# One stage with an order per engine for loading, retention and feed-forward, in a six-layer decoder kernel

### What is the reference?

```python
def channel_group_norm(x, gamma, beta, num_groups):      # mean and variance over T and the 16 channels of a group
    xt = x.transpose(0, 2, 1).reshape(B, g, D // g, T)
    xn = (xt - xt.mean((2, 3))) / sqrt(xt.var((2, 3)) + eps)
    ...
def _L0_attn_ref(x, ...):
    residual = x
    xn = channel_group_norm(x, norm_g, norm_b, 16)
    q, k, v = l2_normalize(xn @ qw.T), l2_normalize(xn @ kw.T), xn @ vw.T    # norms over all 256 columns
    sim = einsum('bhnd,bhmd->bhnm', qh, kh) / sqrt(dh) * dmask               # dmask: gamma_h ** (n - m), causal; 16 heads of 16
    x = residual + einsum('bhnm,bhmd->bhnd', sim, vh) @ ow.T + ob
    residual = x
    xn = channel_group_norm(x, ffn_norm_g, ffn_norm_b, 16)
    return residual + silu(xn @ w1.T + b1) @ w2.T + b2
x = x + _L0_attn_ref(_layernorm(x), ...)
```

### What was edited?

The three stages become one, `front_stage`, in which each engine has a list of its own. A digit after a step is its chunk, block or half block; `-` and `+` after it mean the block before and after, and `!4` the trip in which alone it stands.

```diff
-    # one group norm for both batch entries, at the end of load_stage and of retention_stage
+        gn1, gn2 = GroupNorm(nc, R, ctx, "gn1", R.t["gn1"]), GroupNorm(nc, R, ctx, "gn2", R.t["gn2"])   # gather, mix, variance, take_root, finish (b)
+        xg = [sb("xg0", KD * BLK), R.t["bw2"][:, 0:KD * BLK]]          # two, one in the room of a later weight
+        vp, vd = [sb(f"v{n}", 2 * VP) for n in range(2)], ...          # VP = D + DH, zeroed once on GpSimd
+        a = [sb("a0", 4 * 512), R.t["bw1"]]
+        ktok, rq, ynew: two each
 key copies (DVE before, ACT after)
-                    for par in range(2):
-                        ins = nc.vector.tensor_scalar(kp[par][:, :], kt[:, :], W["parity"][:, par:par + 1], None, ALU.mult)
+                    for par in range(2):
+                        ins = nc.scalar.activation(kp[par] ..., ps[:, 2:4, :], ACT.Copy, scale=W["parity"][:, par:par + 1])
 value copies (DVE)
-                    for par in range(2):
-                        nc.vector.scalar_tensor_tensor(vp[b][par][:, :], vps, rk[:, 0:1], W["col_parity"][:, par * D:(par + 1) * D], ALU.mult, ALU.mult)
+                    nc.vector.tensor_scalar(
+                        vp[b][:, :].rearrange("p (h w) -> p h w", h=2)[:, :, 0:D].rearrange("p h (q g e) -> p h q g e", g=2, e=DH)[:, :, :, 0, :],
+                        vps.rearrange("p (q h e) -> p h q e", h=2, e=DH), rk[:, 0:1], None, ALU.mult)
 query norms
-                    16 matmuls of qsq with ones
+                    nc.gpsimd.tensor_tensor(qss[:, :], qsq[:, 0:BLK], qsq[:, BLK:2 * BLK], ALU.add)   # then 4 matmuls of qss
 residual (GpSimd)
-                    nc.gpsimd.tensor_tensor(R.y[:, tokens(i, s)], ynew[:, :], R.rows[:, :], ALU.add)   # R.x + R.y later, in ffn_stage
+                    nc.gpsimd.tensor_tensor(x, x, R.rows[:, :].unsqueeze(1).to_broadcast([P, SUB, D]), ALU.add)
+                    nc.gpsimd.tensor_tensor(x, x, ynew[n % 2][:, :], ALU.add)
 state
-                    state times "keep" for each block
+                    first chunk of a batch entry writes the state, no state matmuls there; last chunk makes no update
 transfers (SyncE)
-            load_named(R, A, sp, R.third, R.s_w)             # in retention_stage, bw1 and bw2 among them
+            load_named(R, A, sp, R.third, R.s_w)             # right behind the first layer's weights
+            sp.wait_ge(o_ready, NB * SUB)
+            sp.wait_ge(kv_ready, NB * SUB)
+            load_named(R, A, sp, LENT, R.s_b)                # bw1, bw2
```

More of the change, by code:

```diff
@@ L244, in load_named, with __init__, sb, block @@
         sp.dma_start(R.t[n][0:A[n].shape[0], :], A[n]).then_inc(signal, 16)
-def load_stage(nc, R, A):
+class GroupNorm:
+    def __init__(self, nc, R, ctx, name, gn):
+        def sb(n, w):
+            return ctx.enter_context(nc.sbuf_tensor(f"{name}_{n}", [P, w], F32))
+        self.nc, self.R, self.gn = nc, R, gn
+        self.own, self.moments_ready, self.groups_ready, self.var_ready, self.root_ready, self.made = (
+            R.sem(f"{name}_{n}") for n in ("own", "moments_ready", "groups_ready", "var_ready", "root_ready", "made"))
+        self.stats = sb("stats", 6 * KD * NB)
+        self.gin, self.sq, self.tmp, self.root = ([sb(f"{n}{b}", w) for b in range(B)] for n, w in (("gin", 3 * KD), ("sq", KD), ("tmp", KD), ("root", KD)))
+        self.scale, self.shift = sb("scale", KD * B), sb("shift", KD * B)
+        self.chain = None
+    def block(self, k, i):
+        return self.stats[:, (k * NB + i) * 6:(k * NB + i) * 6 + 6]
+    def pairs(self, b):
+        return self.gin[b][:, 0:2 * KD].rearrange("p (k c) -> p k c", c=2)
+    def of_batch(self, t, b):
+        return t[:, :].rearrange("p (k b) -> p k b", b=B)[:, :, b]
+    def gather(self, dve, b):
+        nc, gin = self.nc, self.gin[b]
+        self.chain = self.chain or Chain(dve, self.own)
+        for k in range(KD):
+            ins = nc.vector.bn_aggr(gin[:, 2 * k:2 * k + 2], self.stats[:, (k * NB + b * (NB // B)) * 6:(k * NB + (b + 1) * (NB // B)) * 6])
+        self.chain.link(ins)
+        means = self.pairs(b)[:, :, 0]
+        nc.vector.tensor_tensor(gin[:, 2 * KD:3 * KD], means, means, ALU.mult).then_inc(self.moments_ready, 1)
+    def mix(self, pe, b, ps):
+        pe.wait_ge(self.moments_ready, b + 1)
+        self.nc.tensor.matmul(ps[:, 0:3 * KD], self.R.t["group_mean"][:, :], self.gin[b][:, :], start=True, stop=True).then_inc(self.groups_ready, 1)
+    def variance(self, dve, b, ps):
+        nc, gin, sq, tmp = self.nc, self.gin[b], self.sq[b], self.tmp[b]
+        dve.wait_ge(self.groups_ready, b + 1)
+        self.chain.link(nc.vector.tensor_copy(gin[:, :], ps[:, 0:3 * KD]))
+        means, variances = self.pairs(b)[:, :, 0], self.pairs(b)[:, :, 1]
+        nc.vector.tensor_tensor(sq[:, :], means, means, ALU.mult)
+        self.chain.link(nc.vector.tensor_tensor(tmp[:, :], variances, gin[:, 2 * KD:3 * KD], ALU.add))
+        nc.vector.tensor_tensor(tmp[:, :], tmp[:, :], sq[:, :], ALU.subtract).then_inc(self.var_ready, 1)
+    def take_root(self, act, b):
+        act.wait_ge(self.var_ready, b + 1)
+        self.nc.scalar.activation(self.root[b][:, :], self.tmp[b][:, :], ACT.Sqrt, bias=self.R.eps[:, 0:1]).then_inc(self.root_ready, 1)
+    def finish(self, dve, b):
+        nc, gn, sq, tmp = self.nc, self.gn, self.sq[b], self.tmp[b]
+        scale, shift = self.of_batch(self.scale, b), self.of_batch(self.shift, b)
+        dve.wait_ge(self.root_ready, b + 1)
+        self.chain.link(nc.vector.reciprocal(tmp[:, :], self.root[b][:, :]))
+        self.chain.link(nc.vector.tensor_tensor(scale, tmp[:, :], gn[:, 0:KD], ALU.mult))
+        self.chain.link(nc.vector.tensor_tensor(sq[:, :], self.pairs(b)[:, :, 0], scale, ALU.mult))
+        nc.vector.tensor_tensor(shift, gn[:, KD:2 * KD], sq[:, :], ALU.subtract).then_inc(self.made, 1)
+    def column(self, t, k, i):
+        at = k * B + i // (NB // B)
+        return t[:, at:at + 1]
@@ new lines, with front_order @@
+FRONT_HEAD = {
+    "PE": "n0 n1 g0",
+    "ACT": "l0 l1 n0 n1 g0 l2 l3",
+    "DVE": "l0 l1 n0 n1 c0 c1 g0 h0 j0 X0 l2 n2 l3 n3",
+    "POOL": "",
+}
+FRONT_BODY = {
[4 rows of a table added]
+}
+FRONT_TAIL = {
[3 rows of a table added]
+    "POOL": "",
+}
+def front_order(engine):
+    order = [(st[0], int(st[1:])) for st in FRONT_HEAD[engine].split()]
+    seen = set(order)
+    for j in range(-1, NB + 2):
+        for st in FRONT_BODY[engine].split():
+            if "!" in st:
+                name, only = st.split("!")
+                if int(only) == j:
+                    order.append((name[0], int(name[1:])))
+                continue
+            name, i = st.rstrip("+-"), j + st.count("+") - st.count("-")
+            op = (name[0], i * SUB + int(name[1:]) if name[1:] else i)
+            if 0 <= i < NB and op not in seen:
+                order.append(op)
+    return order + [(st[0], int(st[1:] or 0)) for st in FRONT_TAIL[engine].split()]
@@ L255, in load_stage @@
         block = ctx.enter_context(nc.Block())
+        less = lambda c: max(c - 1, 0)
+        first = lambda c: c % (NB // B * SUB) == 0
+        last = lambda c: first(c + 1)
+        states = lambda c: c - c // (NB // B * SUB)
         @block.sync
@@ L275, in _ @@
         @block.vector
         def _(dve):
[L277 to L354, removed]
@@ L357 @@
[L357 to L387, removed]
-        nc.vector.tensor_tensor(by_batch(R.g_shift[:, :]), gn[:, KD:2 * KD].unsqueeze(2).to_broadcast([P, KD, B]), by_batch(sq[:, :]), ALU.subtract)
-    def tensor(self, pe, ps):
-        pe.wait_ge(self.moments_ready, 1)
-        self.nc.tensor.matmul(ps[:, 0:12], self.R.t["group_mean"][:, :], self.gin[:, :], start=True, stop=True).then_inc(self.groups_ready, 1)
-    def scalar(self, act):
-        act.wait_ge(self.var_ready, 1)
-        self.nc.scalar.activation(self.root[:, :], self.tmp[:, :], ACT.Sqrt, bias=self.R.eps[:, 0:1]).then_inc(self.root_ready, 1)
@@ new lines, in _ @@
+            load_chain, chain, weights = Chain(dve, load_own), Chain(dve, own), Chain(dve, rhs_own)
+            for st, n in front_order("DVE"):
+                c, i, s, b = n, n // SUB, n % SUB, n % 2
+                if st == "l":
+                    dve.wait_ge(R.s_x[n], 16)
+                    load_chain.begin(n, 1)
+                    block_stats(nc, R, load_chain, load_carrier, load_moments, n)
+                elif st == "n":
+                    dve.wait_ge(roots_ready, n + 1)
+                    rstd = R.rstd[:, n * SUB:(n + 1) * SUB]
+                    nc.vector.reciprocal(rstd, rstd).then_inc(rstd_made, 1)
+                    dve.wait_ge(rstd_made, n + 1)
+                    for t in range(SUB):
+                        ins = nc.vector.tensor_scalar(
+                            R.y[:, tokens(n, t)], R.x[:, tokens(n, t)], R.mv[:, 2 * (n * SUB + t):2 * (n * SUB + t) + 1],
+                            R.rstd[:, n * SUB + t:n * SUB + t + 1], ALU.subtract, ALU.mult)
```

(192 more changed lines are left out.)

397 lines of the change are left out of this document (138 added, 259 removed).

### What did one profiled run look like?

One profiled execution on the slowest core, in us unless ns is written; L12 is line 12 of the kernel. 1 busy time (PEld: TensorE's weight loads), 2 busy tenths in 40 slices (PEclk: granted clock), 3 DMA queues, 4 the chain that ended last, 5 costly groups with the idle time before them and its releaser, 6 DMA issues. The chain is left out here.

```text
span 970.0 us, 18214 instructions
## 1 busy us (share of the span) xinstructions
PE 861.8 (89%) x6582; PEld 544.2 (56%) x6582; DVE 684.0 (71%) x2324; ACT 371.7 (38%) x752; POOL 45.6 (5%) x50
## 2 busy tenths in 40 slices
PE   3799999699779999984699999998999998799996
PEld 2467667588444545433346777876435344445665
DVE  6478669344888788866744555556887798678987
ACT  2223232213123434253375434343244444334555
POOL 0111120110000000000100000003000000000000
PEclk9999999799889999998699999999999999999999
DMA  7720000000000000000000000000000000000001
GB/s 258 275 98 2 1 2 2 1 1 1 1 1 2 1 2 1 2 2 1 0 1 1 1 2 1 1 1 2 1 2 1 2 1 1 1 1 1 1 23 66
DMA packets 12231, 18.47 MB, mean 19 GB/s; under 512 B 2672, under 2 KB 8560, under 8 KB 11760
## 3 DMA queue, kind: packets, MB, share of 16 engines
q1 hardware_dynamic: 12144, 17.32, 5.1%
HBM read 15.22 MB, written 2.10 MB: 18 GB/s over the span
## 5 line engine op out<-in xcount | busy, mean ns | idle before, releaser
L1178 ACT ACTIVATE xa_w<-xa_ps 103x1024 f32<-103x1024 f32 (+1 forms) x96 | 92.5, 1022 | 82.5 <-PE xa_ps L1124 62.6
L1093 PE MATMUL xa_ps<-xa_kb,xa_qt 32*128 32x308 f32 x512 | 78.9, 485 | 9.3 <-DVE xa_mx L960 4.5
L960 DVE CUSTOM_DVE_ANT_0 xa_junk<-xa_ps,xa_far 128x154 bf16<-128x154 f32 x256 | 63.6, 314 | 17.6 <-PE xa_ps L1093 17.5
L947 DVE TENSOR_SCALAR xa_pen<-xa_ps 128x616 bf16<-128x616 f32 x64 | 50.8, 794 | 25.3 <-PE xa_ps L1093 25.2
L960 DVE CUSTOM_DVE_ANT_0 xa_junk<-xa_ps,xa_pen 128x154 bf16<-128x154 f32 x256 | 65.9, 313 | 2.2
L1893 PE MATMUL bn_ps<-bn_hs,diag 128*128 128x512 f32 x128 | 62.0, 608 | 0.4 <-issue 0.4
L1108 PE MATMUL xa_ps<-xa_qt,xa_kb 32*103 32x512 f32 (+1 forms) x384 | 58.1, 632 | 4.3 <-ACT xa_w L1178 2.7
L1093 PEld LDWEIGHTS xa_ps<-xa_kb,xa_qt 32*128 32x128 f32 x512 | 33.9, 190 | 45.6 <-issue 38.9
L1138 PE MATMUL xa_ps<-xa_w,xa_vb 103*32 103x512 f32 (+1 forms) x384 | 50.6, 596 | 0.4
L1138 PE MATMUL xa_ps<-xa_w,w_den_rows 103*32 103x512 f32 (+1 forms) x384 | 50.2, 592 | 0.0
L960 DVE DVE_READ_ACCUMULATOR2_ANT xa_mx<- 128x1 f32 x512 | 42.3, 83 | 0.0
(11 more groups left out here) (273 smaller groups left out, 1771.5 us busy)
## 6 DMA issues: line engine op xcount, KB each, us to landing
x_res<-in_x SPq DMA_DIRECT2D x4, 512.0 KB, 5.6
w_bw<-in_bw SPq DMA_DIRECT2D x2, 1024.0 KB, 11.1
out_x<-x_res SPq DMA_DIRECT2D x4, 512.0 KB, 2.9
w_w<-in_w SPq DMA_DIRECT2D x2, 512.0 KB, 5.9
w_decay<-in_decay SPq DMA_DIRECT2D x1, 1024.0 KB, 8.0
w_ctx<-in_ctx SPq DMA_DIRECT2D x1, 616.0 KB, 5.9
w_x_wq<-in_x_wq SPq DMA_DIRECT2D x2, 256.0 KB, 3.7
w_x_wk<-in_x_wk SPq DMA_DIRECT2D x2, 256.0 KB, 3.9
```

The source lines that it names most:

```text
L947: nc.vector.tensor_scalar(pen[u % 3][:, m * 2 * PAIR:(m + 1) * 2 * PAIR].rearrange("p (g k) -> p g k", g=2), ps[:, at:at + 2, 0:PAIR], 0.0 ...
L960: ins = nc.vector.tensor_tensor_reduce(junk[:, at * CTX:(at + 1) * CTX], ps[:, bank("M", m, u) + h // 2, off:off + CTX], mask, 1.0, -3e38, ...
L1093: ins = nc.tensor.matmul(ps[:, bank(st, n, u) + g, 0:PAIR], qt[i % 2][r, kk * BLK + s * P:kk * BLK + (s + 1) * P], kb[b][kk][r, :], start= ...
L1178: nc.scalar.activation(w[(u * 3 + n) % 5][0:MT[n], h * 2 * BLK:(h + 1) * 2 * BLK].rearrange("p (g n) -> p g n", g=2), ps[0:MT[n], at:at + ...
```

### What were the times without the change?

| | before |
|---|---|
| time, median of 3 runs | 971.98 us (971.85 to 974.57) |
| profiled execution | 972.18 us, span 970.0 us |
| PE busy | 861.8 us (89%), 6582 instructions |
| DVE busy | 684.0 us (71%) |
| ACT busy | 371.7 us (38%) |
| POOL busy | 45.6 us (5%) |
| 0 to 24.25 us: PE / DVE busy | 7.85 / 16.65 us |
| 97.00 to 121.25 us: PE / DVE busy | 23.00 / 15.28 us |
| 169.75 to 194.00 us: PE / DVE busy, granted PE clock | 15.01 / 8.54 us, 0.79 |

### Did it help?

New time over old: 0.9854, so faster.

The kernel takes 958.03 us (median of 4, 956.55 to 962.47) where the kernel before takes 972.97 us (median of 4): a ratio of 0.9854, interval 0.9824 to 0.9884, 14.9 us faster. The profiled execution took 962.47 us, the slowest of the four, with a span of 959.5 us.

A forecast was written before the change was run, and what follows sets the result against it. The prediction took DVE to set the retention's block period. It summed 19 us from four blocks, 5 from the start and 7 from the feed-forward joint to 31 us: 972 - 31 = 941 us, range 929 to 955.

The forecast's parts named there:

- the two joints: Stage boundaries before and after the retention: an earlier first projection, 5 us, and feed-forward filling PE's gap, 7 us; 12 together.
- The step that failed: Retention blocks of 512 tokens: less DVE work and idle time saves 4.7 us each, 30.5 instead of 35.2, 19 for four.
- the turn of a block: Between retention blocks, DVE idles 8.1 us awaiting PE's projections and ACT's copies; only 1.3 us more of it was to go.
- DVE sets the period: Retention: DVE, without idle time inside the chunks, was said to set the 35.22 us step period of a block.
- The start: Before the retention: awaiting one batch's norm and the weights, the first projection starts near 25.5 us instead of 30.48, 5 us earlier.
- The joint to the feed-forward: Between the retention's last transpose and first feed-forward matmul, 9.2 us: first-batch feed-forward fills all but 2, gaining 7.
- The way to the other side: Retention blocks: PE and DVE wait for each other, GpSimd slows DVE, 8.1 us more per block, about 992 us; slower: chance 0.04.
- The unchanged stages: After the retention: the feed-forward matmuls themselves were said to stay, with no gain or loss counted.

### Why was the prediction wrong?

The forecast was 941 us (929 to 955); the kernel took 958.03. The direction was right, the gain 14.9 us instead of 31.

The main cause of the measured outcome: the two joints between the old stages give 18.1 us (8.4 before the first scores, 9.7 between the last product with the values and the first feed-forward residual), and the four blocks of the retention give nothing, 128.1 us before and 128.5 after, mainly because each of two group-norm steps stands at a place in PE's fixed order where its input or its bank comes late. Moving just those two steps took the blocks to 116.5 us and the kernel to 946.12 us, 12 us faster than as changed, with the front part ending 12.7 us earlier. The joints gave 6 us more than the forecast 12, which hid part of the miss in the blocks.

- *The step that failed: 4.7 us for each block, 19 us for four, from DVE's lighter load and a part of its idle time at the turn of a block.* The two middle periods did fall from 35.2 to 30.3 and 29.3 us, as forecast (30.5). But the first period was 36.1, and from the first scores of block 3 to its last product with the values it took 32.7 us instead of 22.6. The forecast took the period of an undisturbed block for all four and left out that group norms by batch put a chain over DVE, PE and ACT into blocks 0 and 3. PE waited at these steps 3.56 and 2.94 us, and its mean granted clock (1.2 or 2.4 GHz at a time) was 0.95 and 0.87 of full in these two blocks. With the steps moved, the clock stayed full there, these two blocks were 12.0 us shorter (6.1 us of idle time of PE and 5.9 us of its busy time) and the middle two were unchanged. The four blocks then took 11.6 us less than before the change, not 19: block 3 still took 25.6 us, 3.0 more than before. In the new order the output projection and the transpose of block 2's last chunk fall into this stretch, and PE waits 0.81 and 1.62 us just before its last product; no run puts that order back.
- *"DVE sets the period."* That was wrong. In the kernel before, PE was busy 33.1 of the 35.2 us of a middle block and DVE 26.0. Taking one of two value scalings off DVE alone there, 7.6 us of work, shortened the blocks by 3.0 us, ended the feed-forward 1.9 us earlier and made the whole kernel no faster (976.94 us, 0.2 to 0.6% slower). In the changed kernel, 1.9 us of DVE work put back into each block lengthened the middle two by 0.4 and 0.0 us, and half of the value projection left out, 1.7 us of PE work in each, shortened them by 1.3: PE bounds the middle blocks. In blocks 0 and 3, where PE waits for DVE at the group norms, the same DVE work cost 2.5 (most of it through a lower granted clock) and 1.8 us, so that the feed-forward ended 5.5 us later. That the middle periods came out near the forecast was luck: PE's busy time in block 1 fell from 33.1 to 29.2 us (with full clock and one scaling less, the kernel before had 32.2), and DVE's idle time at the turn was the time that PE needed for projections, not slack. Which part of the change took the work off PE was not run by itself; the sums of the query norms, one of them, fell from 1.92 to 1.05 us a block.
- *The start, 5 us: first projection near 25.5 us instead of 30.48, since one batch entry's norm is enough.* It was 9.75 us at the first projection (30.48 to 20.73) and 8.4 at the first scores. One batch entry's norm needs only half of the load's layer norms, and the weights were there by then; the forecast had taken 25.5 us for them. With the start put back behind all four layer norms the kernel took 966.38 us.
- *The joint to the feed-forward, 7 of the 9.2 us in which PE does next to nothing.* It was 9.7 us. With the feed-forward held back until both norms are made the kernel took 967.99 us.
- *The way to the other side* (PE and DVE waiting for each other, 8.1 us more for a block) named the right kind of loss; it hit two blocks of four. It also named GpSimd work that slows DVE; no run shows that this had a part in the two waits.
- *The unchanged stages.* They were forecast to stay. In the profiled executions they took 729.8 us before and 737.1 after, and PE was busy 8.2 us longer in them (662.5 and 670.7 us) though their code is the same but for one wait for weights. Much of the difference sits where PE pauses between stages, with granted clocks of 0.69 against 0.90 and 0.81 against 0.91 in windows of 24 us at the same distance from the feed-forward's end. Over all eight profiled executions these stages took 729.8 to 737.2 us; what decides it was not settled. So the 17.8 us at the end of the feed-forward need not show in full in the medians, which differ by 14.9 us.

### What carries over to other kernels?

When engines get lists of their own, look at each rare step, such as a norm made once for a batch, as closely as at the steady trip: on an engine that works through its list in order it stops everything behind it until its own input comes (3.56 us here), so place it where its input and its bank have been ready for a while. Before calling an engine the bound because it has no idle time, take the other's view: work taken off a busy engine is worth little if its neighbour has no waits to give back (3.0 us of 7.6 here). The answer can differ from block to block: look at each stretch by itself. A forecast for a pipelined loop needs a term for the first and the last trip beside the period.

### What did the runs show of the hardware?

GpSimd work slows some DVE instructions by a multiple. Timeline of the kernel after, DVE and GpSimd side by side:

```profile
20.43 4.71 POOL L566 TENSOR_TENSOR x_res<-x_res,ob_b 128x1024 f32<-128x1024 f32 x2
...
23.06 3.20 DVE L431 TENSOR_SCALAR y_res<-x_res,mv,rstd 128x256 f32<-128x256 f32 x4
...
28.67 1.38 DVE L431 TENSOR_SCALAR y_res<-x_res,mv,rstd 128x256 f32<-128x256 f32 x4
...
69.25 2.56 POOL L575 TENSOR_TENSOR front_qd<-front_qt,w_q_decay 128x512 f32<-128x512 f32 x2 [0.58 <-PE front_ps L679]
69.60 2.35 DVE L496 SCALAR_TENSOR_TENSOR front_state<-front_state,w_chunk_decay,front_upd 128x128 f32<-128x128 f32 x2
...
77.52 0.61 DVE L496 SCALAR_TENSOR_TENSOR front_state<-front_state,w_chunk_decay,front_upd 128x128 f32<-128x128 f32 x2
```

Four layer-norm scalings took 3.20 us beside a GpSimd addition and 1.38 us without; two state updates took 2.35 us beside one and 0.61 us where none ran. The Trainium skill, page "SBUF — State Buffer", section "Who interferes with whom", says that a DVE instruction with two SBUF inputs contends with GpSimd instructions that read SBUF, and that scalings in a 2-port mode do too; the trace agrees, 0.61 to 2.35 us for the first kind and 1.38 to 3.20 us for the scalings, whose mode no run here shows. The decay products, which read PSUM, kept their 681 ns; four of them at 47.14 us, beside GpSimd additions, took 2.48 us.

A wait does not always bring PE to half clock. Behind the same wait of 0.85 us on the scaled values at the second chunk, the value projection took 1.10 us in block 1 (at 73.28 us) and 1.62 us in block 3 (at 132.90 us), and in the kernel with the norms moved, behind a wait of 0.81 us, 1.10 us in block 3 as well.
